# Removing 88 filler matmuls between the first products of a gated quantised attention and FFN kernel

**Profiler page.** One profiled execution on the slowest core, in us unless ns is written; L12 is line 12 of the kernel. 1 busy time (PEld: TensorE's weight loads), 2 busy tenths in 40 slices (PEclk: granted clock), 3 DMA queues, 4 the chain that ended last, 5 costly groups with the idle time before them and its releaser, 6 DMA issues.

```text
span 110.4 us, 1745 instructions
## 1 busy us (share of the span) xinstructions
PE 103.4 (94%) x653; PEld 58.4 (53%) x658; DVE 79.6 (72%) x132; ACT 52.7 (48%) x50; POOL 56.0 (51%) x69
## 2 busy tenths in 40 slices
PE   2988999979899999999999999999999999999990
PEld 2977874434446446446446444464464554544670
DVE  0359688368898988992526628889879999999221
ACT  4006798877794682999997000435352030030000
POOL 3234919231593207988999980222089999000000
PEclk9999999999999999999999999999999999999999
DMA  1999999999999999500043144000000310040431
GB/s 47 325 372 423 417 410 405 413 410 408 408 414 408 405 408 408 200 3 3 0 190 135 61 190 190 0 0 3 0 0 6 150 40 0 0 190 0 190 142 56
DMA packets 6345, 21.62 MB, mean 196 GB/s; under 512 B 832, under 2 KB 1088, under 8 KB 6336
## 3 DMA queue, kind: packets, MB, share of 16 engines
q1 hardware_dynamic: 6192, 21.50, 49.5%
q10 hardware_dynamic: 144, 0.00, 0.1%
HBM read 17.31 MB, written 4.19 MB: 195 GB/s over the span
## 4 chain that ended last, share of the span: by engine, by line
PE 72%; DMA 13%; SPq 5%; DVE 3%; ACT 2%; issue 2%; POOL 1%; DVEq 0%
PE spare_bank L728 25%; PE ffn_bank L728 19%; DMA ctx_raw<-ctx_kv 13%; PE yT_bank L702 5%; PE ffn_bank L773 5%; PE att_bank L711 4%; SPq L211 3%; PE spare_bank L711 3%; PE ffn_bank L711 3%; PE yT_bank L711 3%; SPq L203 2%; PE yT_bank L773 2%; PE att_bank L702 2%; DVE y L499 1%; ACT ctx_u L381 1%
## 5 line engine op out<-in xcount | busy, mean ns | idle before, releaser
L314 POOL TENSOR_TENSOR y<-y,bias_g 128x1024 f32<-128x1024 f32 x8 | 21.6, 2721 | 0.2 <-DVE y L532 0.2
L381 ACT ACTIVATE ctx_u<-ctx_raw,par,inv 128x1024 uint8<-128x1024 f32 x15 | 18.1, 1230 | 1.0 <-DMA ctx_raw<-ctx_kv 0.9
L402 ACT ACTIVATE norm<-y,y_beta,y_alpha 128x1024 f32<-128x1024 f32 (+1 forms) x9 | 10.2, 1144 | 15.0 <-POOL y_beta L293 12.8
L301 POOL TENSOR_SCALAR ctx_q<-ctx_u,nzero 128x1024 bf16<-128x1024 uint8 x12 | 13.4, 1122 | 5.0 <-ACT ctx_u L381 3.2
L728 PE MATMUL spare_bank<-w,n_lo 128*128 128x512 f16 x64 | 14.6, 379 | 0.0
L728 PE MATMUL spare_bank<-w,n_hi 128*128 128x512 f16 x64 | 14.6, 379 | 0.0
L556 DVE SCALAR_TENSOR_TENSOR w_differs<-w,w_raw 128x1024 uint8<-128x1024 f16 x8 | 14.2, 1789 | 0.0
L290 POOL TENSOR_TENSOR y_alpha<-y_var,neg_half 128x1 f32<-128x1 f32 x8 | 4.4, 550 | 18.7 <-DVE y_var L503 18.7
L711 PE MATMUL att_bank<-ctx_q,aT 128*128 128x512 bf16 x45 | 11.7, 379 | 0.9 <-DVE ctx_q L493 0.6
L509 DVE BATCH_NORM_STATS2 y_stats<-y 128x6 f32<-128x512 f32 x16 | 10.3, 685 | 1.0
L728 PE MATMUL ffn_bank<-w,n_lo 128*128 128x512 f16 x48 | 10.8, 379 | 0.0
(11 more groups left out here) (79 smaller groups left out, 153.0 us busy)
## 6 DMA issues: line engine op xcount, KB each, us to landing
ctx_raw<-ctx_kv SPq DMA_DIRECT2D x16, 512.0 KB, 14.7
y<-x SPq DMA_DIRECT2D x8, 512.0 KB, 13.0
w_raw<-w_t SPq DMA_DIRECT2D x8, 512.0 KB, 16.6
out<-y SPq DMA_DIRECT2D x7, 512.0 KB, 2.6
bias_g<-bias SPq DMA_DIRECT2D x1, 512.0 KB, 15.9
out<-y SPq DMA_DIRECT2D x1, 256.0 KB, 2.0
out<-y SPq DMA_DIRECT2D x2, 128.0 KB, 1.9
par<-params ACTq DMA_DIRECT2D x1, 3.5 KB, 3.9
```

The costliest lines, as they stand in the source:

```text
L301: nc.gpsimd.tensor_scalar(ctx_q[:, k, :], ctx_u8[:, k, :], nzero2[:, :], 1.0, ALU.add, ALU.mult).then_inc(ctx_q_pool, 1)
L314: nc.gpsimd.tensor_tensor(y[:, t, :], y[:, t, :], bias_g[:, :], ALU.add).then_inc(y_bias_ready, 1)
L381: nc.scalar.activation(ctx_u8[:, k, :], ctx_raw[:, k, :], ACT.Identity, bias=zero2, scale=inv2[:, :]).then_inc(ctx_u8_ready, 1)
L402: nc.scalar.activation(norm[:, t % 2, cols], y[:, t, cols], ACT.Identity, bias=y_beta[:, t:t + 1], scale=y_alpha[:, t:t + 1]).then_inc(nor ...
```

**Old kernel.**

| | before |
|---|---|
| median of three runs | 112.3 us |
| profiled execution: time / span | 112.2 us / 110.4 us |
| TensorE matmul busy | 103.4 us (94%), 653 records |
| VectorE busy | 79.6 us (72%) |
| ScalarE busy | 52.7 us (48%) |
| GpSimd busy | 56.0 us (51%) |
| DMA | 21.62 MB, mean 196 GB/s |

**Task.**

```python
def fake_quant(x, scale, zp):
    q = jnp.clip(jnp.round(x / s + z), 0.0, 255.0)
    return (q - z) * s
...
x = x + tanh(g_xattn[0]) * matmul(fake_quant(layernorm(x), x1_scale, x1_zp), fake_quant(ctx, x2_scale, x2_zp))
...
x = x + tanh(g_ffn[0]) * (einsum('bsi,oi->bso', layernorm(x), weight * weight_scale) + bias)
```

**Modification.** The helper `fill` and its three calls (28, 40 and 20 matmuls) go. The warm-up loop of 72 and everything else stay.

```diff
-            def fill(n):
-                for _ in range(n):
-                    nc.tensor.matmul(ffn_bank[:, 0:P], ident_bf[:, :], ident_bf[:, :], start=True, stop=True)
-
...
             transpose_x(0)
-            fill(28)
             xT_kept(0)
             ctx_ready(0)
             first_attention((0,), (0,))
-            fill(40)
             ctx_ready(1)
             first_attention((0,), (1,))
             transpose_x(1)
-            fill(20)
             transpose_x(2)
             xT_kept(1)
             first_attention((1,), range(2))
```

**Outcome.** Run time went up by 1.7%.

Without the fillers the kernel takes 114.15 us, the median of six runs (113.16 to 114.58), against 112.25 us before (six runs, 111.66 to 112.56). The ratio is 1.0166, 95% interval 1.0129 to 1.0202. The profiled execution took 113.16 us with a span of 111.4 us, and is the fastest of the six. A ratio is formed from the undisturbed runs of both kernels, so that it need not be the quotient of the medians.

What follows compares the result with a forecast made beforehand. Operand arrival bounds the first products, then TensorE is saturated to the end. Half rate for about 3.4 us leaves 1.7 us over; gaps of 0.56 and 0.2 us absorb part, about 1.0 us stays: 113.3 us, range 112.0 to 114.8.

Steps and rivals of the forecast that it cites:

- no filler is on the path: TensorE's early waits: the 88 fillers, about 5.3 us, only fill them; the product after them starts 0.06 us after its operand.
- the loss comes through the clock: Without fillers TensorE has about 2.4 us of records from 7.8 to 15.5 us, so its clock was expected to fall.
- 1.7 us of work left over: Dense products from 15.54 us run at half rate for about 3.4 us, leaving 1.7 us of work over.
- a pause of 0.56 us: TensorE's idle before the product on context rows 7 at 23.18 us, released by VectorE; expected to absorb part of the leftover.
- a smaller one of 0.2 us: A second TensorE gap, of 0.2 us, expected to absorb part of the leftover work along with the 0.56 us idle.
- about 1.0 us net: What stays of the leftover work after the two gaps; with TensorE saturated, about 1.0 us reaches the end in full.
- the term of the low clock: Dense products from 15.54 us at half rate for about 3.4 us: 1.7 us left over, about 1.0 us staying.
- A later rise would cost up to 2.5 us: If TensorE's clock rose back later than assumed, the cost would be up to 2.5 us.
- at an unchanged clock the removal gives back at most 0.1 us: Whole kernel: if the clock stays the same, removing the fillers gains at most 0.1 us.
- The other side: No pause exceeds some 2 us, the clock stays high, data arrival sets everything: 112.2 us; chance of within half a per cent 0.36.

**Why the prediction was right on the outcome and missed a term.**

**The main cause: TensorE's clock falls to half rate for want of matmul work between the first products, and dense products then run at it.** In the changed kernel's trace the granted clock is 0.50 from 12 to 18 us, and products that start 0.22 us apart at full clock start 0.42 us apart. Two runs show that this is the cause and no companion. With 28 and 20 fillers put back and the middle 40 left out, one program took 111.34 to 111.57 us in the six runs where the mean granted clock was 1.000, and 112.73 to 112.91 us in the four where it was 0.985. And with only the middle 40 put back the clock stayed up and the kernel took 111.42 us, against 114.15 us with none. That the instructions in the queue might do it was refuted: 88 fillers of 8 by 8 columns did not hold the clock (0.966 to 0.985 in ten runs, ratio 1.0066, 1.0031 to 1.0100).

**Right: no filler is on the path, and the loss comes through the clock.** The prediction said that the operands' arrival sets the start of the first products, that the clock would fall, that dense products would run at half rate, and that the rest would reach the end in full, since TensorE is nearly gapless from there. In the profiled run the shift is 0.76 us where tile 0 is finished and 0.76 us at the last matmul.

**The terms of the sum.** The forecast was 1.7 us of work left over, of which a pause of 0.56 us and a smaller one of 0.2 us absorb part: about 1.0 us net. In the profiled run 1.53 us were left over (0.32 us of late start and 1.21 us at half rate), and 0.76 us of it arrived. What absorbed the rest was one pause, of 0.73 us from start to start, which the profile shows as 0.56 us of idle; the second pause was a missing matmul record and not a gap. That the absorbed part came out right is luck.

This run is the fastest of six; their median is 1.9 us above the kernel before, nearly twice the forecast 1.0 us. So the term of the low clock was mis-sized for the likely run. It depends on where the low stretch falls. With no fillers it began at about 11.5 us in the profiled run, with 8 by 8 fillers at 13.6 us, with 28 and 20 fillers at 13.7 us. In the run with 8 by 8 fillers it reached to 20.4 us, among dense products, and the last four products on tile 0 started at 24.23 us, against 21.90 us with the clock kept: 2.3 us. That a later low stretch is also what the slower runs without fillers had is not shown, as only the fastest left a trace; their mean granted clock (0.967 to 0.970, against 0.965) does not tell the place, and that of the fastest is lowered by a second low stretch after its last matmul. The forecast named this risk, "A later rise would cost up to 2.5 us", without working it out.

**Wrong: "at an unchanged clock the removal gives back at most 0.1 us".** Removing 48 of the 88 already gives back about 0.9 us: with the middle 40 alone, clock kept, the kernel took 111.42 us against 112.29 us with all 88, ratio 0.9913 (0.9888 to 0.9938). The pause of 0.56 us ahead of the last products on tile 0, which the prediction took for a given of the data, was made by the fillers' own instructions: 88 unrolled matmuls lengthen TensorE's program, one load of program text (0.02 MB) then comes at 17 to 18 us among the context loads, and ScalarE waits 0.95 us for a block. With the middle 40 it comes at 22 to 23 us, with 28 and 20 at 21 to 22 us, with none not before 30 us. That the program's length does it was shown by lengthening the program again, by writing out 48 of the looped warm-up transposes, with TensorE's work unchanged: the load came back, at 15 to 16 us, and the ratio went from 0.9913 to 1.0003 (0.9972 to 1.0034). In two of those ten runs the clock fell as well; the other eight, with a median of 111.94 us, put the price of the load at about 0.75 us. ScalarE's wait is not in the one trace of that run, so that the step from the load to the wait rests on the kernel before and on the run with 8 by 8 fillers, which waited 1.43 us. The Trainium skill, page "Runtime: NRT & Kernel Launch", section "Terms", says that an engine's instruction memory is refilled in blocks of 16 KiB; by that, the trace agrees, with one packet of 0.02 MB at a time. How one such load holds up a context block of 512 KB was not tried; that it shares the DMA engines with it is only argued.

**The balance.** From the ratio with the middle 40 alone (0.9913; clock kept, load late) to that with no fillers (1.0166; clock lost, load late) the clock costs 0.0253 x 112.3 = 2.8 us, and from the kernel before to the middle 40 alone 0.0087 x 112.3 = 1.0 us are won. The difference is the measured 1.9 us by construction. The two do not act side by side in the changed kernel: in its profiled run block 7 is centred by 22.24 us, and its products start at 23.95 us. Had the block come as late as before, at 23.13 us, they would not have waited either. The run with 8 by 8 fillers had both, the early load and the low clock, and no pause ahead of these products. So the late load is worth something only while the clock is kept; when it is lost, the work left over fills the pause that the early load makes.

**The other side.** That the clock might stay up because no pause is longer than some 2 us did not come true without fillers: the mean granted clock was 0.965 to 0.970 in all six runs. With one such pause between 28 and 20 fillers it stayed up in six of ten.

**What to carry to other kernels.**

Fillers that keep TensorE's clock are worth what dense work would lose at half rate, here 2.8 us for some 2.4 us of fillers; a warm-up loop ahead of a thin stretch was worth nothing measurable here, as the clock falls again in it (warm-up of 8 instead of 72, no fillers: 113.69 us against 114.15 us). Fewer can be better: 40 in the longest wait held the clock and beat 88, since every unrolled matmul also lengthens the program and moves the loads of its text. Fillers that outlast their wait (as the same 88 in loops of four did: 113.48 us) delay the work behind them. Judge such a change by the granted clock of many runs and not by one profile, because the clock may fall in some executions of a program and not in others, and read the durations of equal matmuls beside it.

**What the runs showed of the hardware that I had not expected.**

- One program has two times by the clock alone: 111.34 to 111.57 us at a mean granted clock of 1.000, 112.73 to 112.91 us at 0.985. Pauses of at most 1.9 us between short pieces of work were enough for the fall.
- The granted clock read 1.00 while four products took 1.89 us, in the run in which the engine had not yet risen once (no fillers, warm-up cut to 8); after a fall the same four take 1.89 us with 0.50 beside them.
- A load of 0.02 MB of program text among context loads that keep the DMA at 410 GB/s costs the kernel about 0.75 us while the clock is kept (medians of 111.94 us against 112.05 us for the kernel before, and 111.42 against 112.29 us); in the profile it is a single packet in the queues' table, and the place where it shows is a wait of ScalarE for a context block.
- Small matmuls in a hardware loop with a body of four took about 90 ns each (3.58 us / 40, 2.57 us / 28), unrolled 60 ns (2.39 us / 40); a third loop took 70 ns (1.40 us / 20), and why it differs is open.
